# GpSimd's side work of an attention tower, moved to other heads

**Profile.** How to read it: one execution, slowest core, us unless ns; L and a number is a source line. 1 busy time by engine, 2 the same in 40 slices (tenths; PEclk the granted TensorE clock), 3 DMA queues, 4 the chain that set the end, 5 groups by cost and what they waited for, 6 DMA issues and landing times.

```text
span 521.4 us, 11973 instructions
## 1 busy us (share of the span) xinstructions
PE 479.7 (92%) x4448; PEld 449.4 (86%) x4448; DVE 379.6 (73%) x956; ACT 342.2 (66%) x926; POOL 239.0 (46%) x225
## 2 busy tenths in 40 slices
PE   4976898999999999999999999999998898799996
PEld 4966787988998999889988998899997787799996
DVE  5576657888888888888888887978798798632220
ACT  3546686787677858785877678777876767343431
POOL 3867645734744383448335742665366452000000
PEclk9999898999999999999999999999999899799999
DMA  8743021004000400120022002200223000000000
GB/s 216 126 74 107 1 39 25 3 1 62 1 3 1 62 1 3 16 47 2 2 32 31 2 3 33 30 1 2 35 30 106 1 3 1 0 16 16 31 31 31
DMA packets 14163, 15.99 MB, mean 31 GB/s; under 512 B 7581, under 2 KB 11876, under 8 KB 13892
## 3 DMA queue, kind: packets, MB, share of 16 engines
q1 hardware_dynamic: 13842, 14.80, 14.3%
q10 hardware_dynamic: 264, 0.43, 0.5%
HBM read 7.36 MB, written 2.36 MB: 19 GB/s over the span
## 4 chain that ended last, share of the span: by engine, by line
PE 48%; DVE 26%; ACT 13%; issue 7%; POOL 2%; DMA 2%; ACTq 1%; SPq 0%; DVEq 0%; POOLq 0%
PE bank L1024 13%; ACT P L699 6%; PE bank L1209 6%; PE bank L1150 6%; PE bank L1053 5%; DVE negmax L863 5%; DVE OT L665 4%; PE bank L1043 4%; PE bank L1079 4%; DVE PT_lo L186 4%; PE bank L1073 3%; DVE hn L838 3%; PE bank L1066 2%; DVE k_lo L186 2%; DVE WT L186 2%
## 5 line engine op out<-in xcount | busy, mean ns | idle before, releaser
L537 POOL TENSOR_TENSOR P<-P,rden 128x512 f32<-128x512 f32 x96 | 99.2, 1043 | 176.6 <-DVE rden L868 176.6
L699 ACT ACTIVATE P<-bank,negmax 128x256 f32<-128x256 f32 x192 | 89.3, 471 | 17.9 <-DVE negmax L863 16.5
L708 ACT ACTIVATE PT_hi<-bank 128x512 fp32r<-128x512 f32 x96 | 57.4, 598 | 56.9 <-PE bank L1053 56.7
L665 DVE TENSOR_TENSOR OT<-bank,OT 64x225 f32<-64x225 f32 (+2 forms) x224 | 84.7, 378 | 5.4 <-PE bank L1073 0.5
L1053 PE MATMUL bank<-ident,P 128*128 128x128 f32 x384 | 62.6, 286 | 16.8 <-DVE PT_lo L186 14.0
L186 DVE TENSOR_TENSOR PT_lo<-bank,PT_hi 128x512 fp32r<-128x512 f32 x96 | 65.2, 679 | 11.0 <-ACT PT_hi L708 10.7
L1053 PEld LDWEIGHTS bank<-ident,P 128*128 128x128 f32 x384 | 41.8, 143 | 29.0 <-issue 16.8
L863 DVE TENSOR_REDUCE negmax<-bank 128x2 f32<-128x512 f32 x96 | 61.5, 682 | 6.0 <-PE bank L1043 5.9
L1066 PE MATMUL bank<-PT_hi,V_hi 128*128 128x256 f32 x192 | 61.7, 321 | 3.0 <-ACT OT L717 1.1
L1024 PE MATMUL bank<-x_hi,wa_hi 128*128 128x256 f32 x192 | 56.0, 301 | 3.3 <-DVE x_lo L186 3.3
L1073 PE MATMUL bank<-WT,val_sb 96*64 96x90 f32 (+1 forms) x528 | 54.9, 257 | 0.4
(11 more groups left out here) (112 smaller groups left out, 1304.5 us busy)
## 6 DMA issues: line engine op xcount, KB each, us to landing
rel_whole<-rel_stage SPq DMA_DIRECT2D x32, 96.0 KB, 3.4
rel_whole<-rel_stage SPq DMA_DIRECT2D x28, 90.0 KB, 2.9
out<-OT SPq DMA_DIRECT2D x8, 192.0 KB, 2.0
raw_sb<-in_qkw SPq DMA_DIRECT2D x3, 384.0 KB, 8.3
raw_sb<-in_qkw SPq DMA_DIRECT2D x6, 192.0 KB, 8.1
val_raw<-in_val_rel SPq DMA_DIRECT2D x3, 264.0 KB, 5.7
pw_sb<-in_proj_w SPq DMA_DIRECT2D x1, 576.0 KB, 5.3
rel_whole<-in_w SPq DMA_DIRECT2D x1, 576.0 KB, 4.2
```

What stands on the lines that cost most here:

```text
L537: pool.tensor_tensor(P[h % 3][:], P[h % 3][:], rden[:, h % 4, :].unsqueeze(2).to_broadcast([128, TC, S]), ALU.mult).then_inc(probs_scaled, 1)
L665: ins = eng.tensor_tensor(dst, src, dst, ALU.add)
L699: ins = act.activation(P[h % 3][:, t, :], score_bank[h % 2][:, t * S:t * S + S], ACT.Exp, bias=negmax[:, h % 4, t:t + 1], accum_out=den[:, ...
L708: act.activation(PT_hi[h % 2][:], pt_bank[:, :].rearrange("p (k q) -> p k q", k=TC), ACT.Copy).then_inc(pt_hi_ready, 1)
```

**Timings so far.**

- time, median of 3 runs: 520.98 us (520.51 to 522.43)
- the profiled execution, its own time: 523.22 us
- its span: 521.4 us
- granted TensorE clock, mean: 0.98
- PE (TensorE) busy: 479.7 us, 92%
- DVE (VectorE) busy: 379.6 us, 73%
- ACT (ScalarE) busy: 342.2 us, 66%
- POOL (GpSimd) busy: 239.0 us, 46%
- POOL `P` line 537, the scaling: x96, 1043 ns each; 176.6 us idle before it, for `rden`
- chain that ended last: PE 48%, DVE 26%, ACT 13%, issue 7%, POOL 2%, DMA 2%

**Task.**

```python
h = tok(x)                                   # embedding + positions, (8, 256, 192)
y = layernorm(h)
q, k, v = heads(y @ qkv_w.T)                 # 12 heads of 64
attn = q @ k.T * scale + q @ rel_k * scale   # relative terms: tab_kv[iv] + tab_kh[ih]
attn = softmax(attn)
h = h + (attn @ v + attn @ rel_v) @ proj_w.T + proj_b
h = h + gelu(layernorm(h) @ in_w.T + in_b) @ out_w
```

**Modification.**

`copy_q` of the three thirds stands behind heads 1, 5 and 9 instead of 3, 7 and 10; `place_rel` of the three thirds stands behind heads 7, 11 and 11 instead of 8, 9 and 11. The operations, their sizes and their waits are the same.

```diff
 TURN, WEIGH = 2, 3
 NORMALISE = 3
-COPY_Q, PLACE_REL = (3, 7, 10), (8, 9, 11)
+COPY_Q, PLACE_REL = (1, 5, 9), (7, 11, 11)
...
                     if h in COPY_Q and b.exists(1):
                         copy_q(b.after(1), COPY_Q.index(h))
                     if h in PLACE_REL and b.exists(1):
-                        place_rel(b.after(1), PLACE_REL.index(h))
+                        for j in range(THIRDS):
+                            if PLACE_REL[j] == h:
+                                place_rel(b.after(1), j)
```

**Predicted.** TensorE, busy 92% of the span, was taken to bound the kernel. Some 1.5 us lost at head 8, less a gain of half a microsecond, gave about +1 us: 522.0 us, range 520.0 to 524.6 us.

**Effect.** The kernel now needs 0.67% less time.

The changed kernel takes 518.71 us (median of 7 runs, 516.62 to 519.32), the kernel before beside it 522.14 us (520.19 to 522.63): ratio 0.9933, 95% interval 0.9908 to 0.9957. It is faster by some 3.5 us, where about 1 us slower was forecast, 522.0 us with a low end of 520.0 us. The spans of the two profiled executions are 517.0 and 521.4 us.

The account below looks back on a forecast made before the run.

Parts of the forecast that it names:

- TensorE hardly waits for GpSimd, so moving GpSimd's work can gain 0.5 us at most: From 100 to 470 us TensorE's transposes waited 0.5 us for GpSimd's scaling, so the gain is at most about that.
- the first placing behind head 7 waits for its DMAs and makes head 8 late: Before head 8's scaling, the placing waits for DMAs landing near 232.1 us: 0.25 us late per batch, some 1.5 us.
- scaling heads 9 and 11 sooner is worth nothing: Scaling of heads 9 and 11 follows heads 8 and 10 at once, but nobody waited for those two scalings.
- the other copies and placings fall into gaps: The copies and the other two placings fall into gaps of several microseconds before the next scaling.
- the strongest way to a faster kernel: DMAs land early enough for head 8, and small waits around heads 9 and 11 are saved: near 519.8 us.

**Why the prediction was wrong.**

The measured outcome, 0.7% faster, has one main cause: in the kernel before, VectorE's layer normalisation in step 3 of a batch was held up by GpSimd's copies of the queries behind head 3, and the change moved those copies behind head 1. The two normalising instructions took 2.44 us a batch beside the copies and take 0.66 us without them; of these 1.78 us, 1.14 us reached the length of the batch. Moving only these copies gave 515.2 us against 521.9 us of the kernel before; leaving them and making all the other moves gave 523.7 us; leaving all of GpSimd's work in place and moving only the normalising by one step gave 514.9 us. Six batches with the collision (6 x 1.14 us gained) and seven with a late head 8 (7 x 0.38 us lost) come to 4.2 us; 3.4 us was measured by the medians, 4.4 us between the two profiled executions.

**Forecast: TensorE hardly waits for GpSimd, so moving GpSimd's work can gain 0.5 us at most.** This is the step that failed: the gain by the copies moved behind head 1 is 6.7 us. The reading of the waits was right, the conclusion not: GpSimd held TensorE up through VectorE, by making VectorE's instructions longer, a path that the forecast put at nothing without a look at VectorE. On VectorE the maxima of the next scores, which ScalarE's exponentials wait for, and the low part of the transposed probabilities, which TensorE waits for, stand behind the normalising. Part of the lost time stood in the profile as TensorE's wait for that low part (11.4 us between 100 and 470 us, 7.0 us after the change). The sign was in the trace of the kernel before: the 32 instructions of the normalising, all 128x192, took from 0.37 to 1.32 us. A mean of 708 ns for a group whose shortest member takes 369 is a question to be asked before any sum. The chain that ended last showed it as well: the normalising stood in it with 2.34 us in one batch, and with 3% of the whole span.

**Forecast: the first placing behind head 7 waits for its DMAs and makes head 8 late by 0.25 us in six batches, 1.5 us in all.** Right in mechanism. The transpose idles 0.25 us in the batch that the forecast took its rows from, and 0.32 us on average of the six between 100 and 470 us. The DMAs landed and the placing began 5.66 us after the first of the four issues, where 5.54 us (226.56 to 232.1) was forecast. Its price was larger: 0.38 us a batch, and seven batches place for the next one, not six, so 2.7 us. The 0.38 us is shown twice, on the average of five inner batches: from 50.27 us for a batch of the kernel before to 50.65 us with all moves but that of the first copies, and from 49.34 us with only the first copies moved to 49.72 us with the whole change. The kernel with all moves but that of the first copies takes some 2 us more than before (ratio 1.0041).

**Forecast: scaling heads 9 and 11 sooner is worth nothing; the other copies and placings fall into gaps.** Right. With the first placing behind head 8, a batch takes 49.32 us with the other moves and 49.34 us without them.

**Forecast: the strongest way to a faster kernel is that head 8 is never late, 519.8 us.** The side was named, the way was not: head 8 was late, and the time was lower all the same.

**What the batches do not explain.** The profiled execution of the changed kernel is 4.4 us shorter than that of the kernel before: 1.0 us until the first row DMAs (line 406, issued once in each batch, which mark the batches; 69.13 against 68.14 us), 1.2 us from there to the second ones, 2.7 us in the five batches after that (50.27 against 49.72 us each), less 0.5 us in the rest. With the first placing put back behind head 8 the changed kernel takes 514.6 us, 4.1 us less than with it behind head 7, and 7 x 0.38 = 2.7 us of that is the wait. Most of the rest goes together with TensorE's granted clock, which is 1.00 (its upper level, 2.4 GHz) nearly throughout and falls to 0.50 (1.2 GHz) here and there. Two windows of 20 us about the start of the feed-forward part show it, first in the changed kernel, then in the kernel before with only the first copies moved (window, length, TensorE's busy us and instructions, mean granted clock, the DMA engines' share and GB/s):

```profile
444.46:464.46 20.00, 17.72 (x107) 0.83 0.03 11
```

```profile
441.57:461.57 20.00, 18.09 (x121) 0.91 0.03 11
```

In the 20 us ahead of these TensorE was busy for 17.15 and 16.73 us, at a granted clock of 1.00 in both. Closer by, in the changed kernel, the clock fell behind 2 us in which TensorE was busy for 0.41 us:

```profile
444.00:446.00 2.00, 0.41 (x4) 0.97 0.00 0
446.00:448.00 2.00, 1.26 (x4) 0.50 0.00 0
450.00:452.00 2.00, 2.00 (x8) 0.50 0.00 0
454.00:456.00 2.00, 2.00 (x19) 1.00 0.00 0
```

From the last row DMAs to the end the changed kernel takes 152.5 us and the kernel with only the first copies moved 150.6 us, and 0.4 us of that is one more late head 8. From the first to the second row DMAs the mean clock was 0.96 in the changed kernel, 0.97 in the kernel before, and 1.00 in the profiled executions of the four kernels in which one number of either was changed; that stretch took 47.9 us in the slowest of these four, with the normalising held up and head 8 late, against 48.9 us in the kernel before. Whether TensorE's shorter waits keep its clock up, or whether it is chance, was not tried, nor what the clock alone costs. The seven runs of the changed kernel lie in two groups, 516.6 to 517.1 us with a mean clock of 0.983 to 0.987 and 518.7 to 519.3 us with 0.979 to 0.983, so the median of 518.7 us also depends on how often each came up.

**What to carry to other kernels.**

Before saying that an engine with slack costs nothing, look for instructions of its neighbour that are longer than others of the same form, and see what ran beside them: an engine can hold another up with no semaphore between them. Where GpSimd copies while VectorE does arithmetic from and to SBUF on a path that others wait for, move one of the two; moving it by a single step was worth 1.2% here. Work that waits for a DMA is placed behind the landing, not behind the first free slot: the scaling behind it inherits the wait.

**What the hardware showed that was not expected.**

VectorE's normalising (fp32, one tensor from SBUF to SBUF) does not run slower beside a GpSimd copy by some factor; its end follows that of the copy, as if it stood still until then. All twelve that met a copy in the kernel before ended 0.11 to 0.13 us after it, whether they took 0.85 or 1.32 us. The thirteenth long one, at 10.53 us, met a GpSimd subtraction and ended 0.12 us after that. An instruction of VectorE begun 0.05 us before the copy, while GpSimd's former instruction still ran, lost to the copy too. In the kernel after, where no copy followed, five that began some 0.11 us before the end of a scaling took 0.37 us all the same. Not every instruction is hit. Statistics of the same `h_sb` (128x192, also SBUF to SBUF) ran beside the copies at their usual 0.35 us each, as in the timeline of the kernel before:

```profile
242.03 1.15 POOL L515 CAST q_hi<-near_hi 128x512 fp32r<-128x512 f32 x1
242.69 0.62 DVE L818 BATCH_NORM_STATS2 stats<-h_sb 128x6 f32<-128x192 f32 x2
```

Those that read PSUM kept their means although other copies now run beside them (`PT_lo` 679 and 681 ns, `negmax` 682 and 683 ns). It goes the other way as well. At the start of the kernel before, the first operation of a placing, which else takes 1.04 us, took 3.16 us beside a VectorE subtraction of two SBUF tensors:

```profile
44.59 2.50 DVE L186 TENSOR_TENSOR val_sb<-val_raw,val_sb 32x2112 fp32r<-32x2112 f32 x1 [1.07 <-ACT val_sb L756]
44.84 3.16 POOL L504 TENSOR_TENSOR rel<-rel_whole,in_low 128x512 fp32r<-128x512 f32 x1
```

The Trainium skill, in "SBUF — State Buffer", section "Who interferes with whom", says that VectorE and GpSimd share one pair of SBUF ports, held for a whole instruction by the one that issues first, that `tensor_scalar` can enter a mode that uses it, and that `tensor_tensor` with both inputs in SBUF contends with GpSimd's reads. The trace agrees for the normalising beside the copies and for the placing beside the subtraction. By the record, though, the normalising at 260.88 us began before the copy at 260.93 us and still was the one held up; GpSimd's own records overlap by 0.06 us there (the scaling ends at 260.99 us), so the order is not certain. The runs here show the blocking and its price; that it is the port which does it is the page's account and was not isolated by a run.
